# A decoder layer in fp32: LayerNorm roots moved to GpSimd, exp(k) kept in PSUM, and a new order of work in the first half

### What is the reference?

```python
x = x + attn(layernorm(x))        # linear attention, 16 heads of 16:
#   qp, kp = elu(q) + 1, elu(k) + 1
#   out = (qp @ (kp.T @ v)) / (qp @ sum(kp) + 1e-6) @ o_w.T + o_b
x = x + xattn(layernorm(x), ctx)  # energy = (ctx @ Wq.T + bq) @ (ctx @ Wk.T + bk).T
#   x_m = layernorm(x) @ softmax(energy).T
x = x + ffn(layernorm(x))
#   hidden = silu(x @ W1.T) * (x @ W3.T);  out = fwht(hidden) @ W2.T
```

### What was edited?

- Roots: DVE keeps the statistics and their aggregation; POOL computes var + eps and raises it to the power -0.5, in `row_rstd`. For the second LayerNorm it also makes the shift. The ten DVE steps go.
- exp(k) is written by ACT over the bank from which k came, in place of a buffer in SBUF, and the DVE operation that follows reads it there.
- `quiet` makes POOL wait until four tiles of the first LayerNorm's second half, and of the third's first half, are normalised. The four W2 remainders on POOL now stand behind the latter.
- The remainders of the q, k and v weights move from POOL to DVE.
- The loads begin with x; the second half of the context comes behind the k and v weights; w1's first half comes ahead of w2.
- PE computes q before k and v of the first half, and the energies of sequences 2 and 3 after the second half's transposes; banks, ACT's order and DVE's order follow.

```diff
-            for nm in ("wxqk", "ctx0", "x0a", "x0b", "qw", "ctx1", "cols", "kvw", "x1", "rowb", "w11", "w2", "w10", "w30", "w31", "ow"):
+            for nm in ("x0a", "x0b", "wxqk", "ctx0", "qw", "cols", "kvw", "ctx1", "x1", "rowb", "w10", "w11", "w2", "w30", "w31", "ow"):
...
+            def row_rstd(layer, g):
+                own = slice(g * TG, (g + 1) * TG)
+                pool.wait_ge(measured[layer, g], 1)
+                nc.gpsimd.tensor_scalar(ve[:, layer, own], mv[:, layer, own, 1], LN_EPS, None,
+                                        ALU.add).then_inc(spread, 1)
...
+                pool.wait_ge(spread, spreads[0])
+                nc.gpsimd.tensor_tensor(rstd[:, layer, own], ve[:, layer, own], half[:, :],
+                                        ALU.pow).then_inc(rstd_done[layer, g], 1)
...
+            def quiet(layer, g):
+                pool.wait_ge(normed[layer, g], TG)
...
-            split_qkv(0)
-            split_qkv(1)
+            row_rstd(0, 0)
+            row_rstd(0, 1)
+            quiet(0, 1)
             residual_bias(0)
+            split_w13(0)
             butterfly(0)
             butterfly(1)
-            split_w13(0)
             split_w13(1)
             butterfly(2)
             residual_bias(1)
             butterfly(3)
             split_w13(2)
+            row_rstd(1, 0)
             butterfly(4)
             butterfly(5)
             split_w13(3)
+            row_rstd(2, 0)
+            quiet(2, 0)
             for i in range(0, 4):
                 split_w2(i)
-            for i in range(0, 14):
+            hidden_lo(0)
+            row_rstd(1, 1)
+            hidden_lo(1)
+            hidden_lo(2)
+            row_rstd(2, 1)
+            for i in range(3, 14):
                 hidden_lo(i)
...
-                nc.scalar.activation(ek[:, t % TG, :].rearrange("p (k c) -> p k c", k=K), kvs[:, t, 0:K, 0:P], ACT.Exp,
-                                     bias=neg1[:, 0:1]).then_inc(k_exp, 1)
+                nc.scalar.activation(bank[where["kv", t]][:, 0:D].rearrange("p (k c) -> p k c", k=K), kvs[:, t, 0:K, 0:P],
+                                     ACT.Exp, bias=neg1[:, 0:1]).then_inc(k_exp, 1)
...
-                nc.vector.scalar_tensor_tensor(out=k1, in0=ek[:, t % TG, :].rearrange("p (k c) -> p k c", k=K), scalar=1.0,
-                                               in1=k1, op0=ALU.min, op1=ALU.max).then_inc(k_done, 1)
+                nc.vector.scalar_tensor_tensor(out=k1, scalar=1.0, in1=k1,
+                                               in0=bank[where["kv", t]][:, 0:D].rearrange("p (k c) -> p k c", k=K), op0=ALU.min, op1=ALU.max).then_inc(k_done, 1)
...
             turn_rows("lnT0", 0, 1)
+            query(0)
+            key_value(0)
+            key_value(1)
+            query(1)
+            key_value(2)
+            key_value(3)
+            turn_rows("lnT0", 1, 0)
+            turn_rows("lnT0", 1, 1)
             energy(2)
             energy(3)
-            key_value(0)
-            query(0)
-            for i in range(1, 4):
-                key_value(i)
-            turn_rows("lnT0", 1, 0)
-            query(1)
-            turn_rows("lnT0", 1, 1)
             turn_att(0)
```

More of the change, by code:

```diff
@@ L33, in decoder_layer @@
     LN_EPS, Z_EPS = 1e-5, 1e-6
-    RSQRT_SEED = 0x5F3759DF
     HAD_SCALE = 1.0 / float(H) ** 0.5
@@ L57, in decoder_layer @@
         ctx_sb = sb("ctx_sb", [P, TOK])
-        ek = ctx_sb[:, :].rearrange("p (t c) -> p t c", c=D)
         wqkv = [sb("wqkv_hi", [P, K, 3 * D], f32r), sb("wqkv_lo", [P, K, 3 * D], f32r)]
@@ L91, in decoder_layer @@
         ve = sb("ve", [P, 3, T])
-        nt = sb("nt", [P, 3, T])
+        nmean = sb("nmean", [P, T])
+        half = sb("half", [P, TG])
         rstd = sb("rstd", [P, 3, T])
@@ L96, in decoder_layer @@
         nqb = sb("nqb", [P, K])
-        sh = sb("sh", [P, 3, T])
         scrap = sb("scrap", [P, 1])
@@ L125, in decoder_layer @@
         normed = {(m, g): sem(f"ln{m + 1}_rows{g}") for m in (0, 2) for g in range(G)}
-        scaled = {(m, g): sem(f"ln{m + 1}_scale{g}") for m in (0, 2) for g in range(G)}
+        measured = {(m, g): sem(f"ln{m + 1}_measured{g}") for m in range(3) for g in range(G)}
+        rstd_done = {(m, g): sem(f"ln{m + 1}_rstd{g}") for m in range(3) for g in range(G)}
+        half_set, spread = sem("half_set"), sem("ln_spread")
         rsum_done = sem("rsum_done")
@@ L177, in emptied @@
             return {"xqk": xqk_done, "lnT0": turned_lo[0], "lnT1": turned2, "lnT2": turned_lo[2],
-                    "energy": exp_done, "q": q_done, "kv": kv_done, "kvm": kvx_done, "attn": attn_done,
+                    "energy": exp_done, "q": q_done, "kv": k_done, "kvm": kvx_done, "attn": attn_done,
                     "aT": aT_done, "attT": attT_done, "o": x1_done, "xm": x2_done, "w2h": w2_lo,
@@ L184, in decoder_layer @@
         BANKS = (
[L185 to L188, removed]
+            (("xqk", 0), ("q", 0), ("energy", 2), ("attn", 1), ("o", 0), ("xm", 1), ("w2h", 0),),
+            (("xqk", 1), ("kv", 0), ("kvm", 0), ("attn", 2), ("o", 1), ("kvm", 3), ("attT", 2),),
+            (("xqk", 2), ("kv", 1), ("attT", 0), ("attn", 3), ("lnT1", 0), ("attn", 4), ("attT", 3),),
+            (("xqk", 3), ("q", 1), ("energy", 3), ("kv", 6), ("lnT1", 1), ("attn", 5), ("lnT2", 0), ("o", 3), ("xm", 2),
              ("lnT2", 2),),
-            (("energy", 0), ("kv", 1), ("kv", 4), ("aT", 0), ("q", 2), ("attn", 6), ("lnT2", 1), ("lnT1", 2),
+            (("energy", 0), ("lnT0", 2), ("kv", 4), ("aT", 0), ("q", 2), ("attn", 6), ("lnT2", 1), ("lnT1", 2),
              ("xm", 3), ("lnT2", 3),),
-            (("energy", 1), ("kv", 2), ("kv", 5), ("aT", 1), ("q", 3), ("attn", 7), ("w2h", 1), ("lnT1", 3),
+            (("energy", 1), ("lnT0", 3), ("kv", 5), ("aT", 1), ("q", 3), ("attn", 7), ("w2h", 1), ("lnT1", 3),
              ("w2h", 3),),
-            (("lnT0", 0), ("kv", 3), ("kvm", 1), ("attT", 1), ("kvm", 2), ("aT", 2), ("w2h", 2),),
-            (("lnT0", 1), ("lnT0", 2), ("attn", 0), ("kv", 7), ("xm", 0), ("aT", 3), ("o", 2),),
+            (("lnT0", 0), ("kv", 2), ("kvm", 1), ("attT", 1), ("kvm", 2), ("aT", 2), ("w2h", 2),),
+            (("lnT0", 1), ("kv", 3), ("attn", 0), ("kv", 7), ("xm", 0), ("aT", 3), ("o", 2),),
         )
@@ L251, in _ @@
         def _(pool):
[L252 to L257, removed]
+            spreads = [0]
+            def row_rstd(layer, g):
[3 more added lines that the diff above has]
+                                        ALU.add).then_inc(spread, 1)
+                spreads[0] += 1
+                if layer == 1:
+                    nc.gpsimd.tensor_scalar(nmean[:, own], mv[:, 1, own, 0], -1.0, None, ALU.mult).then_inc(spread, 1)
+                    spreads[0] += 1
+                pool.wait_ge(spread, spreads[0])
+                nc.gpsimd.tensor_tensor(rstd[:, layer, own], ve[:, layer, own], half[:, :],
+                                        ALU.pow).then_inc(rstd_done[layer, g], 1)
+                if layer == 1:
+                    pool.wait_ge(rstd_done[1, g], 1)
+                    nc.gpsimd.tensor_tensor(shift2[:, own], nmean[:, own], rstd[:, 1, own], ALU.mult).then_inc(scale2, 1)
+            def quiet(layer, g):
+                pool.wait_ge(normed[layer, g], TG)
             def residual_bias(g):
@@ L262, in residual_bias @@
                 pool.wait_ge(normed[0, g], TG)
-                half = res[:, g * TG:(g + 1) * TG, :]
-                nc.gpsimd.tensor_tensor(half, half, ob[:, :].unsqueeze(1).to_broadcast([P, TG, D]),
+                rows = res[:, g * TG:(g + 1) * TG, :]
+                nc.gpsimd.tensor_tensor(rows, rows, ob[:, :].unsqueeze(1).to_broadcast([P, TG, D]),
                                         ALU.add).then_inc(xob_done, 1)
@@ L300, in hidden_lo @@
                                         ALU.subtract).then_inc(hid_lo, 1)
-            split_qkv(0)
-            split_qkv(1)
+            nc.gpsimd.memset(half[:, :], -0.5).then_inc(half_set, 1)
+            pool.wait_ge(half_set, 1)
+            row_rstd(0, 0)
+            row_rstd(0, 1)
+            quiet(0, 1)
             residual_bias(0)
+            split_w13(0)
             butterfly(0)
             butterfly(1)
-            split_w13(0)
             split_w13(1)
@@ L403, in k_exponential @@
                 act.wait_ge(kv_done, t + 1)
-                if t >= TG:
-                    act.wait_ge(k_done, t - TG + 1)
-                nc.scalar.activation(ek[:, t % TG, :].rearrange("p (k c) -> p k c", k=K), kvs[:, t, 0:K, 0:P], ACT.Exp,
-                                     bias=neg1[:, 0:1]).then_inc(k_exp, 1)
+                nc.scalar.activation(bank[where["kv", t]][:, 0:D].rearrange("p (k c) -> p k c", k=K), kvs[:, t, 0:K, 0:P],
+                                     ACT.Exp, bias=neg1[:, 0:1]).then_inc(k_exp, 1)
             def split_w13(m):
@@ L444, in _ @@
             split_qkv(0)
-            for i in range(0, 3):
-                cross_projection(i)
```

(155 more changed lines are left out.)

### Where does the old version spend its time?

How to read it: one execution, slowest core, us unless ns; L and a number is a source line. 1 busy time by engine, 2 the same in 40 slices (tenths; PEclk the granted TensorE clock), 3 DMA queues, 4 the chain that set the end, 5 groups by cost and what they waited for, 6 DMA issues and landing times.

```text
span 147.3 us, 2115 instructions
## 1 busy us (share of the span) xinstructions
PE 130.7 (89%) x726; PEld 109.9 (75%) x726; DVE 93.7 (64%) x250; ACT 62.8 (43%) x122; POOL 56.1 (38%) x36
## 2 busy tenths in 40 slices
PE   7875994995999569679998999999999999999990
PEld 7334883784987369568987888999898888889990
DVE  0599999999949999999699599113304211120331
ACT  4063783592595537089170650335230533313300
POOL 0036890619999913330060330243330640333000
PEclk9999999599999999999999999999999999999999
DMA  4999500041400000000000000000001100000004
GB/s 132 312 369 370 225 0 2 0 147 41 172 2 0 0 0 0 4 0 0 7 0 0 0 0 0 4 0 0 0 0 57 61 29 0 0 0 0 4 0 142
DMA packets 5338, 7.67 MB, mean 52 GB/s; under 512 B 337, under 2 KB 4177, under 8 KB 5329
## 3 DMA queue, kind: packets, MB, share of 16 engines
q1 hardware_dynamic: 5328, 7.54, 15.2%
HBM read 6.49 MB, written 1.05 MB: 51 GB/s over the span
## 4 chain that ended last, share of the span: by engine, by line
PE 64%; DVE 25%; ACT 3%; DMA 3%; issue 2%; SPq 1%; DVEq 0%
PE bank L1132 30%; PE bank L1154 15%; DVE kvs L664 5%; PE bank L1053 5%; PE bank L1087 4%; DVE ln L605 4%; PE bank L1011 3%; DMA res<-x 3%; PE bank L1041 3%; DVE stats L560 2%; DVE qp L649 1%; PE bank L1075 1%; DVE res L621 1%; PE bank L992 1%; DVE nt L587 1%
## 5 line engine op out<-in xcount | busy, mean ns | idle before, releaser
L299 POOL TENSOR_TENSOR hid_lo<-eq,hid_hi 128x512 fp32r<-128x512 f32 x14 | 18.1, 1294 | 41.5 <-ACT hid_hi L329 40.0
L734 DVE TENSOR_TENSOR eq<-bank,qp 128x512 f32<-128x512 f32 x16 | 11.0, 688 | 32.3 <-PE bank L1132 25.1
L1132 PE MATMUL bank<-lnT_hi,w_lo 128*128 128x512 f32 x64 | 20.3, 397 | 0.0
L1132 PE MATMUL bank<-lnT_hi,w_hi 128*128 128x512 f32 x64 | 20.2, 397 | 0.0
L1132 PE MATMUL bank<-lnT_lo,w_hi 128*128 128x512 f32 x64 | 20.1, 394 | 0.0
L329 ACT ACTIVATE hid_hi<-eq 128x512 fp32r<-128x512 f32 x16 | 10.1, 630 | 22.6 <-PE bank L1154 18.6
L1154 PE MATMUL bank<-w_lo,hid_hi 128*128 128x256 f32 x64 | 18.1, 283 | 0.0
L1154 PE MATMUL bank<-w_hi,hid_lo 128*128 128x256 f32 x64 | 18.1, 283 | 0.0
L1154 PE MATMUL bank<-w_hi,hid_hi 128*128 128x256 f32 x64 | 18.1, 282 | 0.0
L434 ACT ACTIVATE qp<-bank 128x512 f32<-128x512 f32 x16 | 9.5, 592 | 15.4 <-PE bank L1132 15.4
L1132 PEld LDWEIGHTS bank<-lnT_lo,w_hi 128*128 128x128 f32 x64 | 12.1, 189 | 2.9
(11 more groups left out here) (112 smaller groups left out, 264.9 us busy)
## 6 DMA issues: line engine op xcount, KB each, us to landing
w_raw<-w1T SPq DMA_DIRECT2D x2, 512.0 KB, 10.1
w2a<-w2T SPq DMA_DIRECT2D x1, 1024.0 KB, 10.8
w_raw<-w3T SPq DMA_DIRECT2D x2, 512.0 KB, 3.3
out<-res SPq DMA_DIRECT2D x3, 256.0 KB, 2.1
ctx_sb<-ctxT SPq DMA_DIRECT2D x2, 256.0 KB, 3.9
res<-x SPq DMA_DIRECT2D x2, 256.0 KB, 3.6
kvs<-kv_wT SPq DMA_DIRECT2D x1, 512.0 KB, 6.2
res<-x SPq DMA_DIRECT2D x1, 512.0 KB, 7.0
```

The source lines that it names most:

```text
L299: nc.gpsimd.tensor_tensor(hs[1][:, i % 3, :], hid[:, i % 2, :], hs[0][:, i % 3, :], ALU.subtract).then_inc(hid_lo, 1)
L734: nc.vector.tensor_tensor(hid[:, i % 2, :], bank[where["lin", i]][:, :], gated[:, i % 2, :], ALU.mult).then_inc(hid_done, 1)
L1132: last = nc.tensor.matmul(ps[:, :], w13[wp][:, which, k, j * P:(j + 1) * P], lnT[xp][:, g, k, :], start=(n == 0 and k == 0), stop=(n == 2 ...
```

### How long did it take before?

| what | value |
|---|---|
| median of 3 runs | 149.26 us (149.08 to 149.64) |
| span of the profiled execution (its own run time is not recorded) | 147.3 us |
| busy: PE, DVE, ACT, POOL | 130.7, 93.7, 62.8, 56.1 us |
| DVE busy, 44 to 66 us | 21.69 us of 22.00 |
| PE busy, 44 to 66 us and 66 to 93 us | 17.26 of 22.00, 26.61 of 27.00 us |
| chain that ended last, shares | PE 64%, DVE 25%, ACT 3%, DMA 3% |

### What happened to the run time?

Slower: a run takes 0.83% more time than it did.

The changed kernel takes 150.66 us (median of ten, 149.85 to 153.15) against 149.28 us; the ratio is 1.0083, 95% interval 1.0056 to 1.011, so it is slower by 0.8%. The profiled execution took 150.9 us and its span is 149.1 us, 1.8 us more than before.

What follows compares the result with a forecast made beforehand. Engine hand-overs bound the kernel up to the first gate matmul, TensorE after it. Roots at 30 + 26.4 + 2 = 58.4 us bring the gate to 67.4, 1.1 sooner: 149.26 - 1.1 gives 148.2 us, range 145.0 to 150.8.

Steps and rivals of the forecast that it cites:

- the third LayerNorm's roots: On GpSimd, before the third LayerNorm's normalising: ready at 58.4 us, against 62.92 before, so 4.5 us gained.
- The k combination: On VectorE: with exp(k) in PSUM, all eight near 0.42 us instead of 1310 ns each, some 7 us less.
- Normalising four tiles with GpSimd quiet: On VectorE: should take 1.4 us, against 2.41 us before.
- Most of VectorE's gain: Doesn't reach the kernel's end, as the third LayerNorm now waits for GpSimd's queue; no size given.
- GpSimd's first FFN weight: Starts near 30 us, after ScalarE rounds that weight behind the q and k exponentials; before, the subtraction began at 27.18.
- eleven wide operations: On GpSimd, between the first FFN weight and the third LayerNorm's roots: about 2.4 us each, 26.4 in the sum.
- two root sequences: On GpSimd, short, up to the third LayerNorm's roots: put at 1 us each, 2 us in the sum.
- From the roots to the first Hadamard product: Normalising ends near 59.9 us, then the first W2 remainder (1.3 us) and hops: Hadamard product near 61.4 us.
- From there to the first gate matmul: Hadamard product to gate on TensorE: 6.6 us before, less about 0.6 of waiting; gate at 67.4 us, 1.1 sooner.
- The later loop: From the first gate matmul at 68.50 us on: stays bound by a nearly gapless TensorE.
- a way in which it ends slower: Third LayerNorm after 61 us, TensorE idles and loses clock: about 151 us; slower by over 0.5% had chance 0.30.
- GpSimd's first wait: GpSimd's wait for ScalarE to round the first FFN weight; 3 us more here or in the roots makes the kernel slower.

### Why was the prediction wrong?

The forecast was 148.2 us, a gain of 1.1; the change cost 1.4 us, 150.66 against 149.28. The step that failed is the time at which the third LayerNorm's roots are ready on GpSimd: it was put at 58.4 us and came at 61.65, and the loads, which the change reorders as well, had no term at all.

The main cause is the order that the change gives GpSimd. The W2 butterflies now stand behind the first FFN weight's remainder, for which GpSimd stands idle for 6.02 us; they end at 57.07 us, where the kernel before ended them at 49.94, and the W2 remainders come only after the third LayerNorm's normalising. ScalarE, VectorE and TensorE wait in turn, and TensorE falls to the low clock (a granted clock of 0.55 from 60 to 64 us and 0.59 from 64 to 68). With the butterflies and the first two remainders moved forward on GpSimd, and nothing else, the kernel took 146.03 us, 2.1% less than before (interval 1.7 to 2.6%), with the clock at 1.00 in that stretch of its trace. A second cost stands beside it: with only the first loads put back in their old order the kernel took 148.13 us. Either cost is larger than the net loss.

- The k combination, VectorE's step on exp(k), should fall from 1310 to some 420 ns: right, 419 ns. Normalising four tiles with GpSimd quiet should take 1.4 us: right, 1.38. The Trainium skill, page "SBUF — State Buffer", section "SBUF: two separate sides", says that a VectorE operation in a mode that uses both ports, or one with two SBUF inputs while GpSimd reads SBUF, and a GpSimd operation lock each other out of a shared pair of ports. The runs agree: with exp(k) in PSUM no combination took over 427 ns though GpSimd worked beside some, and normalising beside GpSimd took 3.27 us.
- Most of VectorE's gain should not reach the end, since the third LayerNorm waits for GpSimd's queue: right, though by another path as well. VectorE waited only 0.26 us for the roots themselves; its statistics came late, and that goes back to GpSimd's butterflies by way of ScalarE.
- The roots were put at 58.4 us: a start of GpSimd's first FFN weight at 30, eleven wide operations (26.4) and two root sequences of 1 us. They came at 61.65. The first FFN weight began at 31.0 (+1.0); the second LayerNorm's root sequence, which has four operations, took 2.28 us from 50.15 (+1.3), the third's 1.35 (+0.35); GpSimd waited 0.41 and 0.92 us for VectorE's statistics, which the sum took as always ready (+1.3); the eleven wide operations took 0.7 us less. That is 3.25 us. The second wait goes back to GpSimd itself: ScalarE's rounding of W2 waits for the butterflies, and the shift rows (tiles to which the second LayerNorm's shift is added), which the statistics need, stand behind it. Moving that rounding alone made the statistics 2.2 us earlier and not the kernel faster (151.05 us), for GpSimd was busy all the same.
- From the roots to the first Hadamard product 3.0 us were forecast, and it was 2.91. From there to the first gate matmul, from which on TensorE has hardly a gap, 6.0 were forecast, and it was 6.90, with the clock low until about 67 us. The same stretch took 5.68 us with butterflies and remainders moved, at a clock of 1.00, and 7.70 with the butterflies moved alone (148.8 us), in an execution whose clock was low to 70 us. So the gate came at 71.46 instead of 67.4 us.
- The loads had no term, though TensorE's first work is on the context, which the change loads behind x. TensorE stood 2.52 us, then took 6.54 us for eight context matmuls, at a slow pace, and the first half was transposed at 15.97 us, 1.15 us later than before. With the old load order that came 3.40 us sooner and the gate 3.35. The roots then came at 58.50 us and the kernel took 148.13 us, close to the 58.4 and the 148.2 forecast. That is luck: GpSimd's first FFN weight began at 27.61 us, 2.4 sooner than the sum had it, and what the sum left out behind it made up for that.
- The later loop was held to stay as it was. It became 1.16 us shorter in the profiled execution; TensorE's idle time in it fell from 4.13 to 3.39 us, which is the larger part. It is the only gain that reached the end of this execution. That VectorE's lighter work is the reason was not tested.
- The prediction named a way in which it ends slower, with 3 us more in the roots or in GpSimd's first wait: roots after 61 us, TensorE idle, clock lost, about 151 us. That is what happened in outline, and being slower by over 0.5% had a chance of 0.30. But the 3 us lay in the waits for statistics too, and TensorE's idle 2.77 us came ahead of the roots, behind ScalarE's shift rows, a path that it didn't have.

The Trainium skill, page "TensorE: Matmul & The Clock Gate", section "Part 1: The HAM clock gate", says that the array runs at half or full rate by how busy it has lately been. The traces agree: in steps of one microsecond the changed kernel's granted clock reads 1.00 until 60 us, 0.50 from 61 to 67 and 1.00 from 68 on, and it fell after TensorE had been busy only 1.97 of four us.

What divides the gain of the moved remainders is only partly known: at an equal mean clock about 0.9 us of the 2.8 us is left, from two executions against three, and the rest goes with the clock or with the start. Whether the two remedies, GpSimd's order and the old loads, add up stays open; they were not tried together. Nor was the rest of the change, the order of work on TensorE and VectorE and the use of the PSUM banks, tried apart.

### What carries over to other kernels?

Work that seems to have slack on an idle engine is not free to be late: look at who stands in order behind its consumers, here the shift rows behind a rounding on ScalarE and the transposes behind a Hadamard product on TensorE. Before loads are reordered, look at which engine's first instruction needs them, not at which seems urgent. And where an order makes TensorE stand still for some microseconds, add what the low clock may take afterwards: here it stood 2.77 us, and the next eight attention matmuls took 2.15 us instead of 1.17.

### What did the runs show that was not expected?

- A power of four numbers for each partition takes GpSimd 1.04 us (0.23 us for an addition of the same size); with its waits the whole sequence for the third LayerNorm took 61.65 - 60.30 = 1.35 us, and VectorE stood only 0.26 us for its end.
- With x loaded first, the eight context matmuls took 6.54 us in one execution and 3.96 us in another, of kernels that are the same up to there, after gaps on TensorE of 2.52 and 2.44 us; the granted clock read 1.00 in both, and what decides is not shown. With x first ten executions spread over 149.85 to 153.15 us, with the context first over 147.11 to 149.1.
- Moving only GpSimd instructions in their order, none added or removed, took the time from 150.66 to 146.03 us (ten executions and four).
